# Scaled copies for the current token's terms, and head sums in two column groups

## What was changed

`eu` becomes a copy of `ek` scaled by exp(time_first), and `nu` a copy of `kv` with the same scale; both are made on ScalarE, so VectorE's product for `nu` is gone. ScalarE makes `nu` at the head of its next step. The head sums of ek go to partitions 0 to 31 of one PSUM area and those of eu to partitions 32 to 63, by matmuls with 32 output columns each; the scan, the denominator and the reciprocal act on 32 partitions, and the spread takes 32 rows. One semaphore now stands for both head sums, and the next v projection waits for kv alone.

```diff
@@ -37,6 +37,7 @@
 MASKED = -1.0e4
 ROPE = 8
 
+LANES_K, LANES_U = slice(0, SEQS * HEADS), slice(SLOT, SLOT + SEQS * HEADS)
 MACROS = 2 * SEQS
 SIDES = 3
 STEPS = SIDES * SEQS
@@ -90,7 +91,7 @@
     for h in range(HEADS):
         for b in range(SEQS):
             out[h * DH:h * DH + DH, C_SUM + b * P + b * HEADS + h] = 1.0
-            out[b * HEADS + h, C_SPREAD + b * P + h * DH:C_SPREAD + b * P + h * DH + DH] = 1.0
+            out[SLOT + b * HEADS + h, C_SPREAD + b * P + h * DH:C_SPREAD + b * P + h * DH + DH] = 1.0
     inv = np.float32(10000.0) ** (-np.arange(0, DR, 2, dtype=np.float32) / np.float32(DR))
     ang = np.arange(T, dtype=np.float32)[:, None] * inv
     trig = [np.cos(ang.astype(np.float64)), np.sin(ang.astype(np.float64))]
@@ -165,7 +166,8 @@
         xT = cut("xT", TILE, ("p (b t) -> p b t", dict(b=SEQS)))
         decay = cut("decay", T)
         hdecay = cut("hdecay", T)
-        ew = cut("ew", 4)
+        ew = cut("ew", 5)
+        decays, first_weight = ew[:, 3:5], ew[:, 2:3]
         ek = cut("ek", 2 * TILE, ("p (a t) -> p a t", dict(a=2)))
         eu = cut("eu", 2 * TILE, ("p (a t) -> p a t", dict(a=2)))
         th = cut("th", 2 * TILE, ("p (a t) -> p a t", dict(a=2)))
@@ -374,6 +376,7 @@
         mix_hi, mix_lo, xT_hi, xT_lo = sem("p1_mixed_hi_ready"), sem("p1_mixed_lo_ready"), sem("p1_xT_hi_ready"), sem("p1_xT_lo_ready")
         proj_done, act1, sums_done = sem("p1_projected"), sem("p1_activated"), sem("p1_head_sums_done")
         c_kv, c_sa, c_den, c_num = sem("p1_times_v"), sem("p1_decayed_sums"), sem("p1_denominator_steps"), sem("p1_numerators")
+        c_nu = sem("p1_first_weighted")
         c_spread, c_wkv, c_gated = sem("p1_reciprocals_spread"), sem("p1_quotients"), sem("p1_gated")
         o_done, resid1 = sem("p1_out_projected"), sem("p1_residual_added")
 
@@ -437,6 +440,7 @@
                 t = s - 1
                 if live(t):
                     pool.wait_ge(c_sa, t * 2 + 2)
+                    pool.wait_ge(c_nu, t + 1)
                     if t >= 1:
                         pool.wait_ge(c_wkv, t)
                     pool.tensor_tensor(num.rearrange("p (b t) -> p b t", b=SEQS), nu.rearrange("p (b t) -> p b t", b=SEQS),
@@ -527,10 +531,17 @@
         def _(act):
             act.wait_ge(weights_in, 32)
 
-            act.activation(ew[:, 0:2], vec[:, V_DECAY:V_DECAY + 2], ACT.Exp).then_inc(act_setup, 1)
+            act.activation(ew[:, 0:3], vec[:, V_DECAY:V_FIRST + 1], ACT.Exp).then_inc(act_setup, 1)
             act.wait_ge(act_setup, 1)
-            act.activation(ew[:, 2:4], ew[:, 0:2], ACT.Exp, scale=-1.0).then_inc(act_setup, 1)
+            act.activation(decays, ew[:, 0:2], ACT.Exp, scale=-1.0).then_inc(act_setup, 1)
             act.wait_ge(pool_setup, 5)
+
+
+            def weigh_first(t):
+                act.wait_ge(c_kv, t + 1)
+                if t >= 1:
+                    act.wait_ge(c_num, t)
+                act.activation(nu, kv, ACT.Copy, scale=first_weight).then_inc(c_nu, 1)
 
 
             def copy_xT(t, par):
@@ -545,13 +556,16 @@
 
 
             def phase1(s, par):
+                if live(s - 1):
+                    weigh_first(s - 1)
                 if not live(s):
                     return
                 if s >= 2:
                     act.wait_ge(c_gated, s - 1)
                 act.wait_ge(proj_done, s * 3 + 1)
                 act.activation(ek[:, par, :], ps[:, 1, :], ACT.Exp).then_inc(act1, 1)
-                act.activation(eu[:, par, :], ps[:, 1, :], ACT.Exp, bias=vec[:, V_FIRST:V_FIRST + 1]).then_inc(act1, 1)
+                act.wait_ge(act1, s * 3 + 1)
+                act.activation(eu[:, par, :], ek[:, par, :], ACT.Copy, scale=first_weight).then_inc(act1, 1)
                 act.wait_ge(proj_done, s * 3 + 3)
                 act.activation(th[:, par, :], ps[:, 3, :], ACT.Tanh, scale=0.5).then_inc(act1, 1)
                 if s == NT - 1:
@@ -754,8 +768,8 @@
             dve.wait_ge(mix_hi, 1)
             dve.tensor_tensor(wmix_lo, wmix, wmix_hi.bitcast(F32), ALU.subtract).then_inc(mix_lo, 1)
             one = cst[:, C_ONES:C_ONES + 1].broadcast_to([P, T])
-            dve.tensor_scalar(decay, one, ew[:, 2:3], None, ALU.mult).then_inc(setup, 1)
-            dve.tensor_scalar(hdecay, one, ew[:, 3:4], None, ALU.mult).then_inc(setup, 1)
+            dve.tensor_scalar(decay, one, decays[:, 0:1], None, ALU.mult).then_inc(setup, 1)
+            dve.tensor_scalar(hdecay, one, decays[:, 1:2], None, ALU.mult).then_inc(setup, 1)
 
 
             def residual(t, done, scale, added, bank):
@@ -767,24 +781,24 @@
 
             def decayed_sums(t, par):
                 dve.wait_ge(proj_done, t * 3 + 2)
-                dve.wait_ge(act1, t * 3 + 2)
+                dve.wait_ge(act1, t * 3 + 1)
                 if t >= 1:
+                    dve.wait_ge(c_nu, t)
                     dve.wait_ge(c_num, t)
                 dve.tensor_tensor(kv, ps[:, 2, :], ek[:, par, :], ALU.mult).then_inc(c_kv, 1)
-                dve.tensor_tensor(nu, ps[:, 2, :], eu[:, par, :], ALU.mult).then_inc(c_kv, 1)
-
-                dve.wait_ge(sums_done, t * 2 + 2)
-                dve.tensor_tensor_scan(sden[:, 1:T + 1], hdecay, ps[:, 4, 0:T], 0.0, ALU.mult, ALU.add).then_inc(c_den, 1)
+
+                dve.wait_ge(sums_done, t + 1)
+                dve.tensor_tensor_scan(sden[LANES_U, 1:T + 1], hdecay[LANES_K, :], ps[LANES_K, 4, 0:T], 0.0, ALU.mult, ALU.add).then_inc(c_den, 1)
                 dve.wait_ge(c_den, t * 3 + 1)
                 if t >= 1:
                     dve.wait_ge(c_spread, t)
-                dve.scalar_tensor_tensor(den, ps[:, 4, T:2 * T], 1e-6, sden[:, 0:T], ALU.max, ALU.add).then_inc(c_den, 1)
-                dve.wait_ge(c_kv, t * 2 + 1)
+                dve.scalar_tensor_tensor(den[LANES_U, :], ps[LANES_U, 4, 0:T], 1e-6, sden[LANES_U, 0:T], ALU.max, ALU.add).then_inc(c_den, 1)
+                dve.wait_ge(c_kv, t + 1)
                 for b in range(SEQS):
                     dve.tensor_tensor_scan(sa[:, b, 1:T + 1], decay, kv[:, b * T:(b + 1) * T], 0.0,
                                            ALU.mult, ALU.add).then_inc(c_sa, 1)
                 dve.wait_ge(c_den, t * 3 + 2)
-                dve.reciprocal(rec, den).then_inc(c_den, 1)
+                dve.reciprocal(rec[LANES_U, :], den[LANES_U, :]).then_inc(c_den, 1)
 
 
             def gate_sums(t, par):
@@ -1134,7 +1148,7 @@
 
             def mixed(s, par, m, passes):
                 if m == 1 and s >= 1 and 0 in passes:
-                    pe.wait_ge(c_kv, 2 * s)
+                    pe.wait_ge(c_kv, s)
                 dst = ps[:, 1 + m, :].rearrange("p (b t) -> p b t", b=SEQS)
                 for i, (w, xs) in enumerate(((wmix_hi, xTh), (wmix_lo, xTh), (wmix_hi, xTl))):
                     if i not in passes:
@@ -1162,7 +1176,7 @@
                 if s == NT:
                     pe.wait_ge(f_lo, 1)
                     pe.wait_ge(act1, NT * 3)
-                    pe.wait_ge(c_kv, NT * 2)
+                    pe.wait_ge(c_kv, NT)
                     gate_up(0, 0, 0)
                     pe.wait_ge(c_den, NT * 3 - 1)
                     gate_up(0, 0, 1)
@@ -1182,19 +1196,19 @@
                     else:
                         pe.wait_ge(c_wkv, t)
                     for b in range(SEQS):
-                        mm = pe.matmul(ps[:, 5, b * T:(b + 1) * T], cst[:, C_SPREAD + b * P:C_SPREAD + (b + 1) * P], rec,
+                        mm = pe.matmul(ps[:, 5, b * T:(b + 1) * T], cst[LANES_U, C_SPREAD + b * P:C_SPREAD + (b + 1) * P], rec[LANES_U, :],
                                        start=True, stop=True)
                     mm.then_inc(c_spread, 1)
                 if live(s):
                     mixed(s, par, 2, (0, 1, 2))
-                    for i, e in enumerate((ek, eu)):
-                        pe.wait_ge(act1, s * 3 + 1 + i)
-                        if s >= 1:
-                            pe.wait_ge(c_den, s * 3 - 1)
-                        for b in range(SEQS):
-                            mm = pe.matmul(ps[:, 4, i * T:(i + 1) * T], cst[:, C_SUM + b * P:C_SUM + (b + 1) * P],
+                    pe.wait_ge(act1, s * 3 + 2)
+                    if s >= 1:
+                        pe.wait_ge(c_den, s * 3 - 1)
+                    for b in range(SEQS):
+                        for e, lanes in ((ek, LANES_K), (eu, LANES_U)):
+                            mm = pe.matmul(ps[lanes, 4, 0:T], cst[:, C_SUM + b * P:C_SUM + b * P + SEQS * HEADS],
                                            e[:, par, b * T:(b + 1) * T], start=(b == 0), stop=(b == SEQS - 1))
-                        mm.then_inc(sums_done, 1)
+                    mm.then_inc(sums_done, 1)
                     norm_turn(pe, norms[1 if s == NT - 1 else 0],
                               0 if s == NT - 1 else s + 1, 1 - par, 0)
                 if s == NT:
```

## What the kernel has to compute

```python
def _wkv(k, v, time_decay, time_first):      # 16 sequences, T = 256, 16 heads of 8
    ...
    ew = jnp.exp(-jnp.exp(time_decay))[None, :, None]
    u = time_first[None, :, None]
    def step(carry, kv):
        sa, sb = carry
        kt, vt = kv
        eu = jnp.exp(u + kt)
        num = sa + eu * vt
        den = sb + jnp.maximum(eu.sum(-1, keepdims=True), 1e-06)
        ek = jnp.exp(kt)
        new_sa = ew * sa + ek * vt
        new_sb = ew * sb + ek.sum(-1, keepdims=True)
        return ((new_sa, new_sb), num / den)
...
x = x + (r * wkv) @ Wo.T     # then a gated FFN, an attention layer, a mixture of experts
```

## Where the time went without the edit

| what | value |
|---|---|
| time, median of 3 runs | 474.17 us (473.36 to 475.55) |
| the profiled execution's own time | 474.01 us |
| its span on the slowest core (core 1) | 472.2 us |
| spans of the 8 cores | 463.2 to 472.2 us |
| busy share PE, DVE, ACT, POOL | 84%, 76%, 52%, 34% |
| chain that ended last: PE, DVE, issue, ACT | 49%, 26%, 11%, 6% |
| period of a steady tile of the recurrence (sden at 55.29, 64.27, 73.21 us) | about 8.95 us |

### One profiled run, no edit

One profiled execution on the slowest core, in us unless ns is written; L12 is line 12 of the kernel. 1 busy time (PEld: TensorE's weight loads), 2 busy tenths in 40 slices (PEclk: granted clock), 3 DMA queues, 4 the chain that ended last, 5 costly groups with the idle time before them and its releaser, 6 DMA issues.

```text
span 472.2 us, 8761 instructions; the slowest of 8 cores (463.2 to 472.2 us)
## 1 busy us (share of the span) xinstructions
PE 395.8 (84%) x3307; PEld 284.1 (60%) x3307; DVE 357.2 (76%) x905; ACT 244.8 (52%) x393; POOL 161.1 (34%) x171
## 2 busy tenths in 40 slices
PE   3869999866999957888888979889899777999994
PEld 1647777745887945566565657666676544544441
DVE  2498999888888747879789887959778784477783
ACT  3415445422343326757576776747667664344444
POOL 1122443214111433626256482744725430000003
PEclk9979999987999966989899998979989998999998
DMA  7960000000000000000000000000000000000000
GB/s 189 284 242 1 0 2 1 2 0 0 2 0 1 1 1 1 2 1 1 1 2 1 1 1 2 2 1 1 1 1 1 3 2 1 0 2 0 0 1 22
DMA packets 3321, 9.25 MB, mean 20 GB/s; under 512 B 304, under 2 KB 1840, under 8 KB 3024
## 3 DMA queue, kind: packets, MB, share of 16 engines
q1 hardware_dynamic: 3280, 8.70, 6.1%
HBM read 8.43 MB, written 0.26 MB: 18 GB/s over the span
## 4 chain that ended last, share of the span: by engine, by line
PE 49%; DVE 26%; issue 11%; ACT 6%; POOL 3%; DVEq 0%; POOLq 0%; ACTq 0%
PE ps L1308 7%; PE ps L1282 7%; PE ps L1260 5%; PE ps L1363 5%; PE ps L1373 4%; DVE probs_first L930 4%; DVE probs_second L937 3%; PE ps L1146 3%; PE ps L1147 3%; PE ps L1271 3%; ACT xn L363 2%; DVE xn L341 2%; DVE search_halves L1090 2%; PE ps L1185 2%; DVE fh L864 2%
## 5 line engine op out<-in xcount | busy, mean ns | idle before, releaser
L498 POOL TENSOR_TENSOR dense<-rot,dense 128x512 fp32r<-128x512 f32 x48 | 61.4, 1282 | 109.5 <-ACT dense L630 109.4
L616 ACT ACTIVATE probs_first<-probs_first 128x1024 f32<-128x1024 f32 x64 | 67.8, 1059 | 44.2 <-DVE probs_first L930 43.3
L930 DVE SCALAR_TENSOR_TENSOR probs_first<-ps,cst 128x1024 f32<-128x1024 f32 x64 | 76.3, 1216 | 10.4 <-PE ps L1282 10.0
L1282 PE MATMUL ps<-dense 32*128 32x512 f32 (+1 forms) x768 | 53.3, 379 | 17.9 <-DVE probs_first L930 9.9
L937 DVE SCALAR_TENSOR_TENSOR probs_second<-ps,cst 128x1024 f32<-128x1024 f32 x32 | 39.2, 1224 | 28.9 <-PE ps L1282 27.8
L1282 PEld LDWEIGHTS ps<-dense 32*128 32x128 f32 x768 | 32.2, 191 | 32.5 <-issue 16.5
L622 ACT ACTIVATE probs_second<-probs_second 128x1024 f32<-128x1024 f32 x32 | 33.9, 1060 | 30.7 <-DVE probs_second L937 30.7
L1308 PE MATMUL ps<-probs_first,vx 128*32 128x256 f32 x512 | 45.4, 430 | 0.8 <-ACT ot L708 0.8
L330 POOL TENSOR_TENSOR rstd<-vareps,minus_half 128x4 f32<-128x4 f32 x24 | 24.4, 1018 | 56.6 <-DVE vareps L318 56.5
L643 ACT ACTIVATE he<-ps,vec 128x512 f32<-128x512 f32 x32 | 22.0, 687 | 39.0 <-PE ps L1363 39.0
L630 ACT ACTIVATE dense<-rot 128x512 fp32r<-128x512 f32 x48 | 29.8, 622 | 10.3 <-DVE rot L902 9.9
(11 more groups left out here) (172 smaller groups left out, 898.7 us busy)
## 6 DMA issues: line engine op xcount, KB each, us to landing
w1s<-w_dram SPq DMA_DIRECT2D x1, 2048.0 KB, 11.7
w2s<-w_dram SPq DMA_DIRECT2D x1, 2048.0 KB, 16.7
cst<-consts_dram SPq DMA_DIRECT2D x1, 897.5 KB, 8.8
fh<-ints_dram SPq DMA_DIRECT2D x1, 576.0 KB, 16.6
x<-x_in SPq DMA_DIRECT2D x2, 256.0 KB, 6.9
wts<-weights_in_dram SPq DMA_DIRECT2D x1, 448.0 KB, 6.4
out_dram<-yout SPq DMA_DIRECT2D x1, 256.0 KB, 2.3
lat<-latent_dram SPq DMA_DIRECT2D x1, 144.0 KB, 3.2
```

Source lines behind the costliest of these rows:

```text
L498: pool.tensor_tensor(slots(r, LO), rot[:, r % 2, :], slots(r, HI).bitcast(F32), ALU.subtract).then_inc(a_lo, 1)
L616: act.activation(p, p, ACT.Exp, scale=12.0 ** -0.5).then_inc(a_p, 1)
L930: dve.scalar_tensor_tensor(probs_first[:, k % 2, 2 * pair:2 * pair + 2, :, :].rearrange("p q i t -> p (q i) t"), ps[:, 2 + 2 * pair:4 + 2 ...
L1282: mm = pe.matmul(dst(q), dense[rows, ring, kp, KEY + j, keys], dense[rows, ring, qp, at:at + 2, queries], start=(i == 0), stop=(i == 2))
```

## Expected

The TensorE and ScalarE loop was taken to bound the steady tiles, so only the ends gain: 0.6 + 0.4 + 0.6 = 1.6 us off 474.2 gives 472.5, stated as 472.3 us, range 469.8 to 474.6 in 8 of 10 cases.

## Measured

The edit cost 0.94% of the run time.

The changed kernel takes 478.69 us, median of 4 runs (478.48 to 479.12), against 474.36 us for the kernel before beside it. The ratio is 1.0094, 95% interval [1.0071, 1.0116]: 0.9% slower, where 472.3 us was forecast.

What follows compares the result with a forecast made beforehand.

Steps and rivals of the forecast that it cites:

- the loop that sets the pace of the steady tiles: Recurrence stage, seven steady tiles: the loop through TensorE and ScalarE decides, its later links untouched, so VectorE savings only lengthen idle time.
- the two ends: Start and end of the recurrence, VectorE's chain exposed: 0.6 us each without nu, up to 0.4 us from quicker sums at the end.
- the quicker head sums: Steady tiles: an estimated half of 2 x 0.86 us saved, only lengthening idle time; up to 0.4 us gained at the end.
- the way to be slower: Lower TensorE clock in steady tiles, some 4 us each, two giving about 481 us; slower by over 0.5% had chance 0.08.

## Looking back

### Why the prediction was wrong

The forecast was 472.3 us, a little faster; the kernel took 478.69 us, 0.9% more.

**The step that failed** is the sentence on the loop that sets the pace of the steady tiles. Of its links (the copy to xTh, the mixed projections, the spread of the reciprocals to the channels, the last projection, tanh and xn) it says that "none of these is touched", and so the sum has no term for them. The spread was touched: its contraction went from 128 rows to 32. I had read that as the same matmuls on fewer rows. In the trace the four matmuls last as long each, but the weight load ahead of them waits 0.37 us until the last projection is nearly through, and the full-size load after them 0.33 us until the spread is nearly through, whereas at 128 rows the loads run under the matmul before. From the spread's first matmul to the next projection it is 1.05 us instead of 0.68, and a tile of the recurrence takes 9.38 us instead of 8.96. The Trainium skill, "TensorEngine Tiling (Array Packing)", section "Key Properties", says that changing the tiling mode, and not just the tile, drains the TensorE; the trace agrees, with the 0.37 and 0.33 us.

**The 32-row spread is the main cause of the slower time.** Put alone into the kernel before, it made it slower by a ratio of 1.0114 [1.0077, 1.0151], with the tile at 9.38 us; put back to 128 rows in the changed kernel, it gave back 4.0 us of mean core span (472.2 to 468.2 us, uncertain by 2.3) and the tile of 8.96 us. Of the 4.0 us, about 7 x 0.42 = 2.9 us, an estimate, are in the tiles themselves: from the first tile's scan of the denominators to the last one's, the profiled executions differ by 2.7 us (67.5 against 64.8, means over the cores). The rest goes along with a lower granted clock (0.938 to 0.932 in the mean); that the clock is its cause was not shown.

**What held.** VectorE's product for nu is worth something only at the two ends, where VectorE's chain is exposed. With the scaled copies alone the steady tile did not move (8.98 us), and the last tile's chain from kv to rec went from 5.16 to 4.56 us, the forecast 0.6. The kernel ran at 0.994 of the time before [0.9894, 0.9985], and the mean core span fell by 2.0 us, uncertain by 1.3, where I had put 2 x 0.6 = 1.2 us. And the quicker head sums bought nothing in the steady tile: TensorE's wait for xn grew from 0.49 to 1.23 us.

**A second step that was mis-sized** is the gain at the two ends: 0.6 us each for dropping nu, and up to 0.4 us for quicker head sums at the handover to the FFN. The sums do end earlier there (the transposes begin 0.06 us behind their xn instead of 0.36), but they put the denominators on partitions 32 to 63, and VectorE's chain from the scan to the residual after the reciprocal grew from 3.89 us, as it is with the copies alone, to 4.24. So the last tile's chain from kv to rec is 4.92 us in the changed kernel: 0.24 us are left of the 0.6. At the handover that chain is exposed: on the core compared, the last spread comes 0.37 us later than with full-width sums. In the mean core span the column-group sums cost 2.1 to 2.2 us, uncertain by 1.6 at the least, which cancels the gain of the copies. The exposed 0.37 us at either end explains about a third of that; the rest goes with a lower mean clock (0.946 with the copies alone, 0.938 with the column-group sums). The profiled executions show it from the first tile on: with the copies alone TensorE has the full clock on all cores between 20 and 36 us and 0.98 between 88 and 100, with the column-group sums 0.92 and 0.87 in the mean. Why the clock is lower was not settled. Idle time left ahead of the transposes in the steady tiles is not the reason: filled by computing the sums twice, the clock stayed at 0.939.

**What I named as the way to be slower**, the lower clock in some steady tile because TensorE has more idle time there, was not what happened: between 36 and 88 us no core of the profiled execution was granted less than 0.98. The clock was lower at the first tile instead, on 5 of 8 cores between 20 and 36 us, where it was 1 of 8 before.

So the change is a sum of three parts, in mean core span: copies -2.0 us, column-group head sums +2.2 us, 32-row spread +4.0 us, together the +4.2 us measured (468.0 to 472.2 us). They are differences taken one after another and so must add up; put alone into the kernel before, the spread cost 5.5 us.

### What to carry to other kernels

Before a contraction is cut to the rows that hold data, look at its neighbours on TensorE: a lone matmul group of another array shape between full-size matmuls can pay for the way in and the way out (0.4 us a time here), and a full-row matmul with zeros in the unused rows was the cheaper form here. When work moves to another partition range, read the gaps of the engine that goes back and forth, not just the durations. A speed-up of work that nothing waits for only moved idle time here (the head sums in the steady tile), so price the side effects of its form first.

### What the runs showed of the hardware that was not expected

- A group of 32-row matmuls takes 1.05 us from its first matmul to the next full-size one, the same columns at 128 rows 0.68 us; single matmuls last 0.37 to 0.38 us in both, by their medians. In these traces the weight loads ran under the matmul ahead where the array shape stayed the same, and waited 0.33 to 0.37 us where it changed (128 to 32 rows and back, and 128 to 32 columns).
- VectorE's steps that alternate between partitions 32 to 63 and all 128 started 0.11 to 0.13 us later after one another than steps that alternate between partitions 0 to 31 and all 128; the durations are nearly alike (0.42 and 0.41 us for den, 1.74 and 1.71 for the reciprocal).
- The clock granted to TensorE in an unchanged stage (180 to 400 us of the profiled executions, mean over the cores) lay between 0.93 and 0.95 in kernels that differ only earlier. Over the whole span, cores and runs it lay between 0.932 and 0.946, and it went along with much of the difference in time.
